# Pre-norm Mamba-2 layer with a LoRA expert block on one core: the order of matmuls over PSUM banks in the output projection and in the B and C projections

## The chip, the cores and the metric

One NeuronCore of a Trainium2 chip. The metric is the device time of one execution in microseconds (us). TensorE is called PE in the rows, VectorE DVE, ScalarE ACT, GpSimd POOL, SyncE SP.

## The reference

The input is 2 rows of 512 tokens with 512 features. Each row goes through a layernorm, a Mamba-2 block with 128 heads of 64 channels (8 groups of B and C, state 128, chunks of 128 tokens), a residual, a second layernorm and a linear layer with 8 LoRA experts, top 2.

```python
def block(x):                                   # per row, L = 512
    proj = x @ in_proj_w.T                      # gate 8192, hs 8192, B 8*128, C 8*128, dt 128
    hBC = silu(conv4(hs, B, C) + conv_b)        # 4 taps along the tokens, per channel
    dt = softplus(dt + dt_bias);  A_dt = -exp(A_log) * dt
    y = ssd_scan(hs * dt, A_dt, B, C) + D * hs  # diagonal part and carried state, in 4 chunks
    xg = y * silu(gate)
    xr = xg * rsqrt(mean(xg * xg over a group's 1024 channels) + eps)
    return (xr * norm_weight) @ out_proj_w.T    # 8192 -> 512
x = x + block(layernorm(x))
x = x + lora_experts(layernorm(x))
```

## The kernel before

The 8192 channels are cut in 64 tiles of 128 (two heads each), eight tiles to a normalisation group. For each of the two rows (`b`) the kernel runs a short stage over the 8 groups of B and C (`bc_steps`) and then a long one over the 64 tiles (`steps`). Each engine has its own program, written out by hand, and meets the others only through semaphores; the queues run in the order of the code. Each product of inputs is computed as three terms of rounded halves (hi times hi, hi times lo, lo times hi), each with its own weight load and 512 columns.

**The stage of B and C.** In step `j` PE multiplies group `g = j` (`project` twice: B, then C, 12 matmuls each, into the two banks of `BC_BANKS[j % 2]`: `bank_a` and `bank_b` for even `j`, `acc[2]` and `acc[3]` for odd `j`). Each of the two adds one to `bc_pe`. Behind that it transposes group `h = j - 2` and multiplies it with C (`G_BANKS`). ACT takes each bank out with the first tap of the convolution (L406, into `u` for B and into `u_c`, which the rows call `y`, for C), DVE adds three taps each (L624), and ACT applies silu (L433). ACT's order in a step is: both first taps of `g`, the rounded weights of `g + 2` (L412, in the last steps those of tile 0 and 1, L441), the copy `b_res` of `h` (L427), both silus of `g`. PE may start the product of `g` when the taps of `g - 2` are done (`bc_conv`).

In step `j = 1` PE transposes `dt_t` and `a_t` (`dt_transposes`, L837, inputs `sqacc` and `yg`), for ACT to copy (`dt_tok` L387, `a_tok` L389), and then sums them (`dt_sums`, L868, L871, L872), for which it waits for `dt_tables`, the second of these copies. ACT's exponentials (L391 to L393) wait for all three sums. At `j = NG + 1` PE starts the gate of tile 0, and waits for `bc_b_done`, the copy `b_res` of group 6.

**The stage of tiles.** In a step PE multiplies tile `tb`'s states, its diagonal part and its off-diagonal part, transposes tile `tx`, and then adds tile `tc`'s part to the output (`project_out`): four banks `acc[0]` to `acc[3]`, one for each 128 tokens, three terms each, 12 matmuls of 512 columns (L951 to L953). Behind them come the gate of tile `ta` (`bank_c`) and the hs of tile `tp` (`bank_a`), 12 matmuls each. The banks `acc` keep adding over the eight tiles of a group; DVE then takes them out (`join_group`, L659, one instruction for each bank), and the first tile of the next group waits for it bank by bank (`group_done`).

Of the kernel before, what the change touches and what calls it, by code (L numbers as in the profile page):

```python
# [11 lines left out]
P = 128  # L12


def preln_mamba2_moe_kernel(nc, x_d, wmain_d, wbc_d, wdt_d, par_d, bcpar_d, head_d, wo_d,
# [10 lines left out]
    NB, NT = x_d.shape[0], x_d.shape[1]  # L26
    T = NT * P
    HID = x_d.shape[3]
    KC = HID // P
    NTILE = wmain_d.shape[0]  # L30
    NG = wbc_d.shape[0]
# [12 lines left out]
    with ExitStack() as ctx:  # L44
        def sb(name, shape, dt=F32):
            return ctx.enter_context(nc.sbuf_tensor(name, shape, dt))

        def psum(name):
            return ctx.enter_context(nc.psum_tensor(name, [P, 512], F32))

        def sem(name):
            return ctx.enter_context(nc.semaphore(name))
# [25 lines left out]
        whi = sb("whi", [P, 2, 2, KC, P], F32R)  # L78
        wlo = sb("wlo", [P, 2, 2, KC, P], F32R)
        xhi = sb("xhi", [P, KC, T], F32R)  # L80
        xlo = sb("xlo", [P, KC, T], F32R)
# [59 lines left out]
        acc = [psum(f"acc{t}") for t in range(NT)]  # L141
# [5 lines left out]
        def head_column(table, tile, c, i):  # L147
            return table[:].rearrange("p c (r i g) -> p r c i g", r=NR, i=2)[:, tile.r, c, i, tile.g:tile.g + 1]

        s = {k: sem(k) for k in (  # L150
            "consts_in consts_pool consts_ready wdt_ready "
            "x_in0 x_in1 phase "
            "ln_stats ln_agg ln_var ln_rstd ln_xn ln_tr ln_hi ln_lo "
            "dt_pe dt_v dt_act dt_tr dt_tables dt_sums dt_done half_tanh fade_done "
            "bc_in0 bc_in1 bc_hi bc_lo bc_pe bc_u0 bc_conv bc_silu bc_tr bc_g bc_b_done bc_g_done "
            "w_in0 w_in1 wo_in0 wo_in1 w_hi w_lo wo_hi wo_lo "
            "hs_pe gate_pe tr_pe state_pe ydiag_pe yoff_pe out_pe ssq_pe "
            "u0 conv silu sgate fall_done mdone scratch_out sdo_in0 sdo_in1 fade_in0 fade_in1 "
# [5 lines left out]
        BC_BANKS = [(bank_a, bank_b), (acc[2], acc[3])]  # L164
# [20 lines left out]
        def at_least(eng, name, value):  # L185

            if value > 0:
                eng.wait_ge(s[name], value)

        def done(eng, name, i, each=1, part=None):  # L190

            if i >= 0:
                eng.wait_ge(s[name], i * each + (part or each))
# [626 lines left out]
        def _(pe):  # L820
            v = nc.tensor

            def split_product(out, lhi, llo, rhi, rlo, start=True, stop=True):

                terms = [(lhi, rhi), (lhi, rlo), (llo, rhi)]
                for k in range(KC):
                    for j, (a, c) in enumerate(terms):
                        last = v.matmul(out, a(k), c(k), start=start and k == 0 and j == 0,  # L828
                                        stop=stop and k == KC - 1 and j == 2)
                return last  # L830

            def project(bank, w_hi, w_lo):
                return split_product(bank[:], w_hi, w_lo, lambda k: xhi[:, k, :], lambda k: xlo[:, k, :])

            def transposes(src, dst):
                for k in range(4):
                    last = v.transpose(dst[:, k * P:(k + 1) * P], src[:, k * P:(k + 1) * P], ident)  # L837
                return last
# [3 lines left out]
            for b in range(NB):  # L842
# [6 lines left out]
                def project_hs(tp):  # L849
                    done(pe, "w_lo", tp.i)  # L850
                    project(bank_a, lambda k: whi[:, tp.q, 1, k, :], lambda k: wlo[:, tp.q, 1, k, :])\
                        .then_inc(s["hs_pe"], 1)

                def project_gate(ta):
                    project(bank_c, lambda k: whi[:, ta.q, 0, k, :], lambda k: wlo[:, ta.q, 0, k, :])\
                        .then_inc(s["gate_pe"], 1)

                def dt_transposes():
                    pe.wait_ge(s["dt_v"], b * 11 + 9)
                    transposes(dt_t[:], acc[1]).then_inc(s["dt_tr"], 1)  # L860
                    pe.wait_ge(s["dt_v"], b * 11 + 10)
                    transposes(a_t[:], acc[0]).then_inc(s["dt_tr"], 1)

                def dt_sums():
                    pe.wait_ge(s["dt_tables"], b * 2 + 2)

                    for c in range(NT):
                        last = v.matmul(bank_d[:, c * P:(c + 1) * P], a_tok[:, c, :], upto[:], start=True, stop=True)  # L868
                    last.then_inc(s["dt_sums"], 1)
                    a_flat = a_tok[:].rearrange("p c h -> p (c h)")  # L870
                    v.matmul(acc[1][:], after[:], a_flat, start=True, stop=True).then_inc(s["dt_sums"], 1)  # L871
                    v.matmul(bank_c[:], ones[:], a_flat, start=True, stop=True).then_inc(s["dt_sums"], 1)  # L872

                def bc(gp, g, h, j, half):
                    if g is not None:
                        pe.wait_ge(s["bc_lo"], b * NG + (g + 1))

                        if j >= 2:
                            pe.wait_ge(s["bc_conv"], (b * NG + (g - 1)) * 6)
                        for k, bank in enumerate(BC_BANKS[j % 2]):  # L880
                            project(bank, lambda kc: whi[:, j % 2, k, kc, :],
                                    lambda kc: wlo[:, j % 2, k, kc, :]).then_inc(s["bc_pe"], 1)
                            if j == 1 and k == 0:
                                dt_transposes()
                    if j == 1:
                        dt_sums()
                    if j == NG:

                        pe.wait_ge(s["bc_conv"], (b * NG + (NG - 1)) * 6)
                        project_hs(Tile(b, 0))  # L890
                    if j == NG + 1:

                        pe.wait_ge(s["bc_b_done"], b * NG + (NG - 1))
                        project_gate(Tile(b, 0))
                    if h is not None:
                        o = j % 2
                        pe.wait_ge(s["bc_silu"], (b * NG + h) * 2 + 1)

                        pe.wait_ge(s["dt_done"], b * 3 + 3)
                        at_least(pe, "bc_b_done", b * NG + h - 1)  # L900
                        transposes(hs[:, o, :], B_BANKS[o]).then_inc(s["bc_tr"], 1)
                        pe.wait_ge(s["bc_silu"], (b * NG + h) * 2 + 2)
                        at_least(pe, "bc_g_done", b * NG + h - 1)
                        for c in range(NT):
                            last = v.matmul(G_BANKS[o][:, c * P:(c + 1) * P], hs[:, o, c * P:(c + 1) * P],
                                            c_res[:, h, c * P:(c + 1) * P], start=True, stop=True)
                        last.then_inc(s["bc_g"], 1)
                bc_steps(b, bc)

                def project_input(tb):  # L910
# [29 lines left out]
                def project_out(tc):  # L940

                    done(pe, "wo_lo", tc.i)
                    done(pe, "y_lo", tc.i)
                    yhi, ylo = y_split[:, tc.q, 0], y_split[:, tc.q, 1]
                    wohi, wolo = wo_split[:, tc.q, 0], wo_split[:, tc.q, 1]
                    for t in range(NT):
                        tok = slice(t * P, (t + 1) * P)
                        if tc.g == 0 and tc.n:

                            done(pe, "group_done", tc.group - 1, NT, t + 1)  # L950
                        v.matmul(acc[t][:], yhi[:, tok], wohi, start=tc.g == 0, stop=False)  # L951
                        v.matmul(acc[t][:], yhi[:, tok], wolo, start=False, stop=False)  # L952
                        last = v.matmul(acc[t][:], ylo[:, tok], wohi, start=False, stop=tc.g == NG - 1)  # L953
                    last.then_inc(s["out_pe"], 1)

                def squares(tc):
# [8 lines left out]
                def step(tq, tp, ta, tx, tb, tc):  # L965
# [21 lines left out]
                    if tc:  # L987

                        if tc.n == 0:

                            pe.wait_ge(s["bc_conv"], (b * NG + NG) * 6)
                        project_out(tc)
                        if tc.g == NG - 1:
                            squares(tc)
# [18 lines left out]
            for lo, hi, products in small_banks:  # L1013
                for n in range(lo, hi):
                    row, t = divmod(n, NT)
# [4 lines left out]
                    for k in range(KC):  # L1020
                        last = v.matmul(products[:, n - lo], ffn_xt[row][:, k, t * P:(t + 1) * P],
                                        w_small[:, k, :], start=k == 0, stop=k == KC - 1)
# [16 lines left out]
            for n, row in enumerate(reversed(range(NB))):  # L1039
                pe.wait_ge(s["f_hw"], len(small_banks))  # L1040
                for t in range(NT):
                    last = v.transpose((acc[3], acc[0])[n][:, t * P:(t + 1) * P], hw[:, row * NT + t, :], ident)
# [72 lines left out]
```

## Time and profile before

| | |
|---|---|
| median of 3 runs | 1711.94 us (1707.36 to 1712.02) |
| the profiled execution | 1708.61 us, its span 1706.7 us |
| PE busy | 1641.2 us, 96% of the span |
| DVE, ACT, POOL busy | 83%, 64%, 40% |
| 512-column matmuls of the output projection | 1536 |
| 512-column matmuls of B and C | 384 |

The span is what the rows show; the execution has 1.9 us around it. A busy time of PE is a sum over instructions whose ends are modelled and which overlap, so the pace of its matmuls is read from the distance of their starts.

### The profile page before, as it was taken

The numbers are of one execution on the slowest core, as the hardware profiler recorded it, in microseconds if no ns is written. First come the engines' busy times: TensorE is split into PE (matmuls) and PEld (weight loads), VectorE is DVE, ScalarE is ACT, GpSimd is POOL, SyncE is SP. The second block draws the span as 40 slices with busy tenths as digits, with TensorE's granted clock in tenths as the row PEclk, the third lists the DMA queues.
The fourth block names the chain that finished last, engine by engine and source line by source line (L and its number), as shares of the span: only waits on it lengthen the run. The fifth ranks groups of instructions, "written<-read, shape, count | busy, mean of one in ns | idle before, by whom it ended". The sixth has DMA issues, their size and how long they took to land.

```text
span 1706.7 us, 29053 instructions
## 1 busy us (share of the span) xinstructions
PE 1641.2 (96%) x9720; PEld 1372.7 (80%) x9720; DVE 1416.8 (83%) x2400; ACT 1099.9 (64%) x2959; POOL 684.3 (40%) x424
## 2 busy tenths in 40 slices
PE   6989999999999999999788999999999999999977
PEld 5778888888888888887677888888888888888865
DVE  5888888888898889888678888888888888888885
ACT  4666666666667666766465666667666766666640
POOL 2324444344444444443323344434443444344330
PEclk9999999999999999999899999999999999999999
DMA  3344444444545444542124545444444444444311
GB/s 125 112 134 134 142 133 128 132 142 128 131 132 142 125 133 134 142 125 80 62 74 144 131 137 138 128 129 139 136 131 126 142 135 127 130 142 134 96 55 50
DMA packets 101507, 210.91 MB, mean 124 GB/s; under 512 B 13552, under 2 KB 30576, under 8 KB 101232
## 3 DMA queue, kind: packets, MB, share of 16 engines
q1 hardware_dynamic: 101360, 209.06, 42.0%
q8 instruction: 79, 1.29, 0.3%
q14 instruction: 68, 0.56, 0.1%
HBM read 205.87 MB, written 3.15 MB: 122 GB/s over the span
## 4 chain that ended last, share of the span: by engine, by line
PE 84%; DVE 11%; ACT 2%; issue 2%; DMA 0%; POOL 0%; POOLq 0%; DVEq 0%; ACTq 0%
PE bank_a L828 19%; PE bank_c L828 18%; PE acc L951 6%; PE acc L953 6%; PE acc L952 6%; PE bank_d L927 6%; PE bank_b L936 6%; PE bank_c L837 4%; PE acc L828 3%; PE bank_b L916 3%; DVE xacc L659 2%; DVE fall L668 2%; PE bank_c L916 1%; PE bank_b L828 1%; DVE state L651 1%
## 5 line engine op out<-in xcount | busy, mean ns | idle before, releaser
L331 POOL TENSOR_TENSOR wlo<-wraw,whi 128x1024 fp32r<-128x1024 f32 x128 | 304.3, 2377 | 803.0 <-PE bank_a L828 785.4
L668 DVE TENSOR_TENSOR_SCAN fall<-fade_row,ident 128x512 f32<-128x512 f32 x256 | 311.8, 1218 | 0.1
L610 DVE SCALAR_TENSOR_TENSOR u<-bank_a,par,u 128x511 f32<-128x511 f32 (+2 forms) x384 | 285.7, 744 | 0.3
L651 DVE SCALAR_TENSOR_TENSOR state<-state,chunk_decay,bank_b 128x64 f32<-128x64 f32 x512 | 121.0, 278 | 194.5 <-ACT state L467 189.8
L455 ACT ACTIVATE x_dec<-bank_c,decay 128x64 f32<-128x64 f32 x768 | 171.1, 322 | 95.8 <-PE bank_c L837 95.8
L455 ACT ACTIVATE x_dt<-bank_c,dt_tok 128x64 f32<-128x64 f32 x1024 | 227.6, 377 | 0.0
L828 PE MATMUL bank_a<-xhi,whi 128*128 128x512 f32 x544 | 213.3, 392 | 4.3 <-DVE y L624 4.3
L828 PE MATMUL bank_c<-xhi,whi 128*128 128x512 f32 x512 | 202.7, 396 | 11.3 <-ACT x_dt L455 11.3
L951 PE MATMUL acc<-wo_split,y_split 128*128 128x512 f32 x512 | 211.1, 412 | 1.7 <-DVE y_split L725 1.7
L828 PE MATMUL bank_a<-xhi,wlo 128*128 128x512 f32 x544 | 211.8, 389 | 0.0
L828 PE MATMUL bank_a<-xlo,whi 128*128 128x512 f32 x544 | 211.7, 389 | 0.0
L447 ACT ACTIVATE u<-bank_a,par 128x512 f32<-128x512 f32 x128 | 99.9, 780 | 158.0 <-PE bank_a L828 158.0
L828 PE MATMUL bank_c<-xlo,whi 128*128 128x512 f32 x512 | 200.7, 392 | 0.0
L828 PE MATMUL bank_c<-xhi,wlo 128*128 128x512 f32 x512 | 200.7, 392 | 0.0
L953 PE MATMUL acc<-wo_split,y_split 128*128 128x512 f32 x512 | 200.6, 392 | 0.0
L952 PE MATMUL acc<-wo_split,y_split 128*128 128x512 f32 x512 | 200.0, 391 | 0.0
L673 DVE TENSOR_TENSOR m_t<-fall,g_res 128x512 f32<-128x512 f32 x256 | 186.2, 728 | 4.5
L352 POOL TENSOR_TENSOR wo_split<-woraw,wo_split 128x512 fp32r<-128x512 f32 x128 | 165.7, 1294 | 9.9 <-ACT wo_split L471 9.9
L504 ACT ACTIVATE sg<-bank_c 128x512 f32<-128x512 f32 x128 | 76.6, 598 | 131.6 <-PE bank_c L828 131.5
L345 POOL TENSOR_TENSOR sqacc<-sqacc,sq 128x512 f32<-128x512 f32 x112 | 145.0, 1295 | 32.4 <-ACT sq L500 32.4
L927 PE MATMUL bank_d<-m_t,x_dt 128*64 128x128 f32 x2048 | 140.1, 279 | 0.0
L492 ACT ACTIVATE y_split<-yg,par 128x512 fp32r<-128x512 f32 x128 | 92.7, 724 | 71.9 <-DVE yg L713 71.9
(238 smaller groups left out, 3213.1 us busy)
## 6 DMA issues: line engine op xcount, KB each, us to landing
wraw<-in_wmain_dram SPq DMA_DIRECT2D x128, 512.0 KB, 4.0
fade_row<-fade_scratch SPq DMA_DIRECT2D x256, 256.0 KB, 4.3
woraw<-in_wo_dram SPq DMA_DIRECT2D x128, 256.0 KB, 3.0
sdo<-exp_acs_scratch SPq DMA_DIRECT2D x256, 96.0 KB, 4.1
wraw<-in_wbc_dram SPq DMA_DIRECT2D x16, 512.0 KB, 3.5
xacc<-in_x_dram SPq DMA_DIRECT2D x2, 1024.0 KB, 6.4
out_dram<-xacc SPq DMA_DIRECT2D x8, 256.0 KB, 2.0
c_res<-in_wbase_dram SPq DMA_DIRECT2D x1, 1024.0 KB, 5.5
```

What stands on the lines that cost most here:

```text
L331: v.tensor_tensor(wlo[:, tp.q].rearrange("p a k c -> p (a k c)"), wraw[:, tp.q, :], whi[:, tp.q].rearrange("p a k c -> p (a k c)").bitcast ...
L345: v.tensor_tensor(sqacc[:], sqacc[:], sq[:], ALU.add).then_inc(s["sq_acc"], 1)
L352: v.tensor_tensor(wo_split[:, tb.q, 1], woraw[:, tb.q, :], wo_split[:, tb.q, 0].bitcast(F32), ALU.subtract).then_inc(s["wo_lo"], 1)
L455: last = v.activation(out[:, c, ch], bank_c[:, c * P + i * HD:c * P + (i + 1) * HD], ACT.Copy, scale=head_column(table, tile, c, i))
L610: v.scalar_tensor_tensor(out=u[:, lag:T], in0=bank_a[:, 0:T - lag], scalar=hp[:, TAP3 - lag:TAP3 - lag + 1], in1=u[:, lag:T], op0=ALU.mult ...
L668: v.tensor_tensor_scan(fall[:, i], fade_row[:, ta.q, i], ident4[:], 0.0, ALU.mult, ALU.add)\
L673: v.tensor_tensor(m_t[:, ta.q, i], chunks(fall[:, i]), g_res[:, ta.g], ALU.mult)\
L828: last = v.matmul(out, a(k), c(k), start=start and k == 0 and j == 0, stop=stop and k == KC - 1 and j == 2)
L927: last = v.matmul(bank_d[i * HD:(i + 1) * HD, c * P:(c + 1) * P], x_dt[:, c, i * HD:(i + 1) * HD], m_t[:, tb.q, i, c, :], start=True, stop ...
L951: v.matmul(acc[t][:], yhi[:, tok], wohi, start=tc.g == 0, stop=False)
L952: v.matmul(acc[t][:], yhi[:, tok], wolo, start=False, stop=False)
L953: last = v.matmul(acc[t][:], ylo[:, tok], wohi, start=False, stop=tc.g == NG - 1)
```

## The change

The same matmuls with the same operands are issued in another order. In `project_out` the loop over the three terms is now the outer one and that over the four banks the inner one, so that the bank changes with every matmul. In the stage of B and C the two products of a group run interleaved, B and C matmul by matmul; both end together, one matmul apart, and `dt_transposes`, which stood between B and C of step 1, now stands behind both.

```diff
@@ -877,11 +877,15 @@
                         if j >= 2:
                             pe.wait_ge(s["bc_conv"], (b * NG + (g - 1)) * 6)
-                        for k, bank in enumerate(BC_BANKS[j % 2]):
-                            project(bank, lambda kc: whi[:, j % 2, k, kc, :],
-                                    lambda kc: wlo[:, j % 2, k, kc, :]).then_inc(s["bc_pe"], 1)
-                            if j == 1 and k == 0:
-                                dt_transposes()
+                        for kc in range(KC):
+                            for i, (w, x) in enumerate(((whi, xhi), (whi, xlo), (wlo, xhi))):
+                                for k, bank in enumerate(BC_BANKS[j % 2]):
+                                    last = v.matmul(bank[:], w[:, j % 2, k, kc, :], x[:, kc, :],
+                                                    start=kc == 0 and i == 0, stop=kc == KC - 1 and i == 2)
+                                    if kc == KC - 1 and i == 2:
+                                        last.then_inc(s["bc_pe"], 1)
+                        if j == 1:
+                            dt_transposes()
                     if j == 1:
                         dt_sums()
                     if j == NG:
@@ -943,14 +947,13 @@
                     done(pe, "y_lo", tc.i)
                     yhi, ylo = y_split[:, tc.q, 0], y_split[:, tc.q, 1]
                     wohi, wolo = wo_split[:, tc.q, 0], wo_split[:, tc.q, 1]
-                    for t in range(NT):
-                        tok = slice(t * P, (t + 1) * P)
-                        if tc.g == 0 and tc.n:
-
-                            done(pe, "group_done", tc.group - 1, NT, t + 1)
-                        v.matmul(acc[t][:], yhi[:, tok], wohi, start=tc.g == 0, stop=False)
-                        v.matmul(acc[t][:], yhi[:, tok], wolo, start=False, stop=False)
-                        last = v.matmul(acc[t][:], ylo[:, tok], wohi, start=False, stop=tc.g == NG - 1)
+                    for j, (y, w) in enumerate(((yhi, wohi), (yhi, wolo), (ylo, wohi))):
+                        for t in range(NT):
+                            if tc.g == 0 and tc.n and j == 0:
+
+                                done(pe, "group_done", tc.group - 1, NT, t + 1)
+                            last = v.matmul(acc[t][:], y[:, t * P:(t + 1) * P], w, start=tc.g == 0 and j == 0,
+                                            stop=tc.g == NG - 1 and j == 2)
                     last.then_inc(s["out_pe"], 1)
```

On PE, step 1 of B and C stands so before, from the last matmul of B on (the names `sqacc` and `yg` are `dt_t` and `a_t`, `acc` any of the four banks):

```order
L828 MATMUL acc<-xhi,wlo 128x512
L837 MATMUL acc<-ident,sqacc 128x128 x4
L837 MATMUL acc<-ident,yg 128x128 x4
L828 MATMUL acc<-xhi,whi 128x512
L828 MATMUL acc<-xlo,whi 128x512
L828 MATMUL acc<-xhi,wlo 128x512
```

After the change the same place, from the middle of the interleaved products to the sums, stands so:

```order
L883 MATMUL acc<-xhi,wlo 128x512 x2
L837 MATMUL acc<-ident,sqacc 128x128 x4
L837 MATMUL acc<-ident,yg 128x128 x4
L868 MATMUL bank_d<-upto,a_tok 128x128 x4
L871 MATMUL acc<-a_tok,after 128x512
L872 MATMUL bank_c<-a_tok,ones 128x512
```

What moved: the eight transposes now stand directly ahead of the sums, with no product of C between them.

On PE, a product of an even step (group 0, 2, 4 or 6) after the change begins so:

```order
L883 MATMUL bank_a<-xhi,whi 128x512
L883 MATMUL bank_b<-xhi,whi 128x512
L883 MATMUL bank_a<-xlo,whi 128x512
L883 MATMUL bank_b<-xlo,whi 128x512
L883 MATMUL bank_a<-xhi,wlo 128x512
L883 MATMUL bank_b<-xhi,wlo 128x512
```

Before, twelve into `bank_a` came ahead of twelve into `bank_b`; now the last of `bank_a` comes one matmul ahead of the last of `bank_b`.

## Rows read from the trace of the kernel before

**Rows 1.** The page: span, busy times, and the chain that ended last.

```profile
span 1706.7 us, 29053 instructions
PE 1641.2 (96%) x9720; PEld 1372.7 (80%) x9720; DVE 1416.8 (83%) x2400; ACT 1099.9 (64%) x2959; POOL 684.3 (40%) x424
PE 84%; DVE 11%; ACT 2%; issue 2%; DMA 0%; POOL 0%; POOLq 0%; DVEq 0%; ACTq 0%
```

**Rows 2.** Waits of PE: who for whom: us in total, times, longest.

```profile
PE bank_c L828 <- ACT x_dt L455: 11.3, 4, 3.4
...
PE acc L951 <- DVE y_split L725: 1.7, 2, 0.9
```

**Rows 3.** Timeline of PE, one output projection: start, duration, instruction.

```profile
971.84 0.47 PE L951 MATMUL acc<-wo_split,y_split 128*128 128x512 f32 x1
972.15 0.39 PE L952 MATMUL acc<-wo_split,y_split 128*128 128x512 f32 x1
...
974.67 0.39 PE L828 MATMUL bank_c<-xhi,whi 128*128 128x512 f32 x1
```

**Rows 4.** Timeline of PE, gate into bank_c and hs into bank_a.

```profile
963.15 0.39 PE L828 MATMUL bank_c<-xhi,whi 128*128 128x512 f32 x1
...
965.65 0.39 PE L828 MATMUL bank_c<-xhi,wlo 128*128 128x512 f32 x1
965.88 0.39 PE L828 MATMUL bank_a<-xhi,whi 128*128 128x512 f32 x1
```

**Rows 5.** Timeline, DVE and PE, where one group ends and the next begins.

```profile
204.56 2.72 DVE L659 SCALAR_TENSOR_TENSOR xacc<-acc,rms,xacc 128x512 f32<-128x512 f32 x4
...
208.92 0.48 PE L951 MATMUL acc<-wo_split,y_split 128*128 128x512 f32 x1
```

**Rows 6.** Timeline, PE and ACT, step 1 of B and C in row 0.

```profile
28.22 0.60 PE L837 MATMUL acc<-ident,sqacc 128*128 128x128 f32 x4
...
29.35 0.59 ACT L389 ACTIVATE a_tok<-acc 128x512 f32<-128x512 f32 x1
...
29.96 1.28 ACT L391 ACT_TABLE_LOAD   x1
...
31.86 1.05 PE L868 MATMUL bank_d<-upto,a_tok 128*128 128x128 f32 x8
```

**Rows 7.** The chain, with time, from the sums to step 4.

```profile
34.67 0.60 ACT exp_acs L391
...
54.01 3.00 PE bank_a L828 x12
```

**Rows 8.** Timeline of ACT, first taps of B (u) and C (y), b_res: steps 4 and 7, b_res of 8.

```profile
59.84 0.76 ACT L406 ACTIVATE u<-bank_a,bcpar 128x512 f32<-128x512 f32 x1
60.50 0.77 ACT L406 ACTIVATE y<-bank_b,bcpar 128x512 f32<-128x512 f32 x1
...
78.16 0.76 ACT L406 ACTIVATE u<-acc,bcpar 128x512 f32<-128x512 f32 x1
80.23 0.78 ACT L406 ACTIVATE y<-acc,bcpar 128x512 f32<-128x512 f32 x1 [1.31 <-PE acc L828]
...
84.99 0.58 ACT L427 ACTIVATE b_res<-bank_c 128x512 f32<-128x512 f32 x1
```

**Rows 9.** Timeline of the weight loads, gate of tile 0, both rows.

```profile
85.62 0.19 PEld L828 LDWEIGHTS bank_c<-xhi,whi 128*128 128x128 f32 x1 [0.20 <-ACT b_res L427]
...
905.67 0.19 PEld L828 LDWEIGHTS bank_c<-xhi,whi 128*128 128x128 f32 x1 [0.18 <-ACT b_res L427]
```

**Rows 10.** The chain, with time: gates of tiles 1 and 2, row 0.

```profile
96.51 3.02 PE bank_c L828 x12
...
107.54 0.04 issue
107.59 4.61 PE bank_c L828 x12
```

**Rows 11.** A stretch after a wait: busy times, PE's granted clock, DMA.

```profile
44.00:48.00 4.00, 3.90 (x11) 3.17 (x12) 3.97 (x4) 3.39 (x5) 1.02 (x1) 0.61 0.43 131
```

## The prediction

> **What bounds the kernel now.** I read the page first, then the waits of PE, then the timeline around the changed places, and the chain there. The page says PE: busy 1641.2 of 1706.7 us, and 84% of the chain that ended last is PE [rows 1]. The waits say that this is no average over stages: over 128 tiles PE waits four times for ACT's `x_dt` (11.3 us) and twice for `y_split` ahead of the output projection (1.7 us) [rows 2], all at the starts of the two rows' tile stages. In the steady tiles nothing keeps PE waiting. So two things can change the time: the pace at which PE issues a 512-column matmul, and the few places outside the steady tiles where PE waits.
>
> **The pace.** The change puts neighbouring matmuls into different banks. If a matmul into the bank of its predecessor paid for that, the trace of before would show it where the bank does change. The gate and the hs of a tile are twelve matmuls into `bank_c` and twelve into `bank_a`. From the first start of the gate to the first of hs it is 965.88 - 963.15 = 2.73 us for twelve, 227.5 ns each, eleven of them within the bank; the step from `bank_c` to `bank_a` is 965.88 - 965.65 = 0.23 us, the same to the 10 ns of the row [rows 4]. The output projection already changes bank after every third: from its second start to the first of the gate behind it are 11 steps, four of them to another bank, in 974.67 - 972.15 = 2.52 us, 229.1 ns each [rows 3]; nothing is faster there. (Its first step is 0.31 us: it comes behind another kind of matmul, and the change leaves that alone.) New changes of bank: in the output projection 11 within a tile for 3, so 8 x 128 = 1024; in B and C 23 within a group for 1, so 22 x 16 = 352; 1376 in all. The number of matmuls and of weight loads (9720 each [rows 1]) stays. I cost the alternation at **0**. Its bounds: the streaming of 512 columns at the upper clock of 2.4 GHz would take 213.3 ns, so at most 227.5 - 213.3 = 14.2 ns could be won at each, 1376 x 14.2 = 19.5 us. On the other side, if all of the 2.52 - 11 x 0.2275 = 0.018 us that the projection has over the pace of the gate came from its four changes of bank, 4.4 ns each, the new ones would cost 1376 x 4.4 = 6.1 us. The step from `bank_c` to `bank_a` is nearest to what is new, and it speaks for 0.
>
> **The output projection's waits.** It ends when it ended, and `out_pe` comes with its last matmul as before. What could hurt is the first tile of a group: it used to need `acc[3]` only at its tenth matmul, and now at its fourth. DVE's four joins run from 204.56 to 207.28, and the first matmul into `acc` starts at 208.92 [rows 5]: all four banks are free 1.64 us ahead of the first. Cost 0, and 1.64 us of cover for it; the other groups have the same distances.
>
> **Step 1 of B and C.** The transposes of `dt_t` and `a_t` stand behind twelve more matmuls: 2.73 us later [rows 4]. ACT's second copy ended at 29.35 + 0.59 = 29.94 [rows 6] and will end at 32.67. PE's sums started at 31.86 [rows 6]; PE has the same work ahead of them in either order, so it would be ready for them at 31.86 again, but now waits for the copy. With the 0.04 us that such a wait takes to be let through (the row "issue" ahead of a gate [rows 10]) they start at 32.71: **0.85 us late**. Behind PE in its queue stands everything: the sums, then the product of step 2. Behind the sums ACT has the exponentials, and the chain runs from `exp_acs` at 34.67 over ACT and DVE to the product of step 4, which PE starts at 54.01, when DVE's taps let it [rows 7]; it is all one chain, and each part of it moves by 0.85 us. ACT's table load for the exponentials (29.96, 1.28 us [rows 6]) follows the copy and would end at 33.95, against 35.52 for the exponential: still hidden. Row 1 has the same order, so 2 x 0.85 = **1.7 us**.
>
> **The end of B.** In a step B's bank was full twelve matmuls ahead of C's; now one. In step 7 ACT took B's first tap at 78.16, while PE filled C's bank, and C's at 80.23, as soon as PE let it [rows 8]. Now B is ready at 80.23 - 0.23 = 80.00, and ACT's two first taps follow each other in 60.50 - 59.84 = 0.66 us [rows 8]: C's at 80.66, 0.43 us late. DVE's taps, the silus and ACT's next copy follow at that distance. In steps 5 and 6 this is hidden, as PE needs the taps of group g only for the product of g + 2; in step 4 ACT came only after both products anyway. In step 8 it isn't: ACT's `b_res` of group 6, at 84.99 [rows 8], stands behind the silus of group 7, and the gate of tile 0 waits for it: the weight load had been idle 0.20 and 0.18 us for it in the two rows [rows 9]. There is no slack, so the gate starts **0.43 us late** in each row, and behind it PE's tile stage: 0.9 us.
>
> Here a rule of the Trainium skill speaks against the change. Perfetto Trace Analysis, Matmuls, says that independent groups of matmuls should rotate through banks so that taking one out overlaps with the matmuls of the next. The order before does that for B and C; the new one takes it away in all 16 steps. By the rule each could cost 0.43 us, 6.9 us in all; the rows above show a cover in all but the last step of a row, where the trace agrees with the rule.
>
> **The sum.** 0 + 0 + 1.7 + 0.9 = +2.6 us on the profiled execution's 1708.61 us (span 1706.7 and 1.9 around it): 1711.2 us. That execution lies 3.3 us below the median of the runs, on which the same sum gives 1714.5. I take the middle, **1713 us**, 0.15% slower than before. A measurement of this kernel can tell about 0.3% (5.1 us) from no change: forecast within it.
>
> **The rivals.**
> 1. *The bank was a price after all.* It could be that a handover costs a little each time, and only a stream that never stays in a bank is rid of it. For it: 227.5 ns is 14.2 over the streaming alone. Against it: the steps to another bank are no shorter [rows 3, 4]. Price -19.5 + 2.6 = -17 us: 1696. In a sentence of its own: TensorE: Matmul & The Clock Gate, "Wait — 56ns, not 53.3ns?", gives 215.7 ns for 512 columns back to back when warm; by it the gain would be 1376 x 11.8 = 16 us.
> 2. *A change of bank costs something* (ends slower). Place: the output projection of every tile, which is on PE's chain without cover. Price up to 4.4 ns each, 6.1 + 2.6 = 8.7 us: 1720. It decides from (5.1 - 2.6) / 1376 = 1.8 ns for each. For it: 229.1 against 227.5 ns [rows 3, 4]. Against it: `bank_c` to `bank_a` in 0.23.
> 3. *The clock falls more often, or less.* At 44 to 48 us, behind a wait, the granted clock was 0.61 of full [rows 11]; a gate that ran partly at the lower level of 1.2 GHz took 4.61 us where another took 3.02 [rows 10], so 1.6 us for each such fall. PE gets one new wait of 0.85 and one of 0.43 in each row, and the old ones shift. One or two falls more or fewer: +-3.2 us, 1710 to 1716; this alone does not decide, with the runs' own spread it may pass 0.3%.
> 4. *The waits are hidden anyway*: if the copy of step 1 or `b_res` had slack that I don't see, +0 to +1: 1711.
>
> **How the numbers follow.** Forecast with rivals 3 and 4: 0.80, of which 0.06 ends over +0.3%, as 2.6 + 3.2 us would, and 0.01 under -0.3%. Rival 1: 0.07. Rival 2: 0.13, of which 0.04 stays under 1.8 ns and so within. Faster 0.08, within 0.73 + 0.04 = 0.77, slower 0.06 + 0.09 = 0.15. Range: the runs before span 4.7 us; down 1706 for the forecast without its cost and with falls fewer, up 1721 for rival 2 with its full price. Rival 1 stays out.
>
> **What would show it.** Start distances of the new output projection's matmuls stay 227 to 229 ns, the whole of one from first start to the gate's behind it 2.83 us; 213 to 216 would prove rival 1, 231 or more rival 2. `y_skip` and `group_done` show no new waits at the projection. At step 1 PE waits for ACT's `a_tok`, and the sums start at about 32.7; the wait of PE's weight load for `b_res` grows from 0.2 to about 0.6 us. The product of step 4 starts at about 54.9, the gate of tile 0 at about 86.9. The prediction is wrong if the pace of the 512-column matmuls moved by 2 ns or more, or if the projection at a group's start waits for the joins.

## The result and the profile after

The changed kernel takes 1715.3 us (median of 10 runs, 1714.33 to 1716.49), beside 1711.34 us for the kernel before in the same series (10 runs, 1707.36 to 1713.12). The ratio is 1.0028, with a 95% interval of 1.0018 to 1.0037: slower, by 4.0 us, where +2.6 had been summed up. It lies in the stated range and inside the 0.3% that was called "within", though the upper end of the interval is past it.

The page of the changed kernel, as in [rows 1], and its group of the output projection (section 5: busy, mean ns of one, idle before):

```profile
span 1713.0 us, 29053 instructions
PE 1645.6 (96%) x9720; PEld 1375.5 (80%) x9720; DVE 1417.2 (83%) x2400; ACT 1100.2 (64%) x2959; POOL 684.1 (40%) x424
PE 84%; DVE 12%; ACT 2%; issue 2%; DMA 0%; POOL 0%; POOLq 0%; DVEq 0%; ACTq 0%
L955 PE MATMUL acc<-wo_split,y_split 128*128 128x512 f32 x1536 | 384.7, 399 | 1.7 <-DVE y_split L725 1.7
```

The number of instructions is the same, and of the shares of the chain only DVE's moved (12% for 11%). The profiled span is 6.3 us longer, more than the 4.0 us between the medians; the runs of the kernel before differ among each other by almost as much.

The waits of PE, as in [rows 2]:

```profile
PE bank_c L828 <- ACT x_dt L455: 11.3, 4, 3.3
...
PE acc L955 <- DVE y_split L725: 1.7, 2, 0.9
PE bank_d L868 <- ACT a_tok L389: 1.5, 2, 0.7
...
PE bank_c L828 <- ACT b_res L427: 0.9, 2, 0.4
```

Two waits are new, both in the stage of B and C: 1.5 us for `a_tok` and 0.9 us for `b_res`, one of each in each row. The output projection waits for nothing that it didn't wait for before.

One output projection of the changed kernel and the first matmul of the gate behind it, beside [rows 3]:

```profile
989.00 3.00 PE L955 MATMUL acc<-wo_split,y_split 128*128 128x512 f32 x12
991.83 0.39 PE L828 MATMUL bank_c<-xhi,whi 128*128 128x512 f32 x1
```

From first start to the gate's it is 2.83 us, in both kernels. Over all the projections of the two traces, the steps at the lower clock left out, a matmul follows the one before it after 229.2 ns on average before and after.

The timeline of PE and ACT in step 1 of B and C, beside [rows 6]:

```profile
30.91 0.60 PE L837 MATMUL acc<-ident,sqacc 128*128 128x128 f32 x4
...
32.03 0.59 ACT L389 ACTIVATE a_tok<-acc 128x512 f32<-128x512 f32 x1
...
32.68 1.16 PE L868 MATMUL bank_d<-upto,a_tok 128*128 128x128 f32 x8 [0.74 <-ACT a_tok L389]
```

The sums start at 32.68 for 31.86. The chain behind them, beside [rows 7]:

```profile
35.59 0.60 ACT exp_acs L391
...
54.93 0.47 PE bank_a L883
```

`exp_acs` starts 0.92 us late for 0.82 at the sums. The weight load of the first sum, which before ran at 31.63, ahead of the sums, now waits for `a_tok` as well and starts at 32.68, and the eight small sums take 1.16 us for 1.05. Then the product of step 4 starts 54.93 - 54.01 = 0.92 us late.

ACT's first taps in step 7 and `b_res`, beside [rows 8], and the weight loads of tile 0's gate, beside [rows 9]:

```profile
80.90 0.78 ACT L406 ACTIVATE u<-acc,bcpar 128x512 f32<-128x512 f32 x1 [1.31 <-PE acc L883]
81.57 0.77 ACT L406 ACTIVATE y<-acc,bcpar 128x512 f32<-128x512 f32 x1
...
86.32 0.58 ACT L427 ACTIVATE b_res<-bank_c 128x512 f32<-128x512 f32 x1
```

```profile
86.95 0.19 PEld L828 LDWEIGHTS bank_c<-xhi,whi 128*128 128x128 f32 x1 [0.63 <-ACT b_res L427]
...
910.15 0.19 PEld L828 LDWEIGHTS bank_c<-xhi,whi 128*128 128x128 f32 x1 [0.64 <-ACT b_res L427]
```

C's first tap is 81.57 - 80.23 = 1.34 us late: 0.92 that came from step 1 and 0.42 from B and C ending together. The gate of tile 0 starts 86.95 - 85.62 = 1.33 us late. Up to this point the working of the prediction can be laid over the trace: 1.28 us had been summed up for a row.

Then comes what the sum did not hold. The chain of the changed kernel at the gates of tiles 1 and 2, first of row 0, then of row 1:

```profile
97.84 4.61 PE bank_c L828 x12
...
110.54 4.40 PE bank_c L828 x12
...
921.05 4.50 PE bank_c L828 x12
...
933.61 4.60 PE bank_c L828 x12
```

The kernel before has 3.02 and 4.61 us for the two gates of row 0 [rows 10]. This is its chain at the two of row 1:

```profile
916.60 4.61 PE bank_c L828 x12
...
929.29 3.02 PE bank_c L828 x12
```

Before, two of four gates ran partly at the lower clock, now all four: 18.11 us for 15.26, +2.85. What the trace of the changed kernel says of the clock there, and the one before at the second of these gates in row 1 (columns: length, PE busy, granted clock, DMA share, GB/s):

```profile
97.00:102.00 5.00, 4.16 (x11) 0.66 0.77 253
110.00:116.00 6.00, 5.46 (x17) 0.72 0.24 89
920.00:925.00 5.00, 3.95 (x11) 0.66 0.78 260
933.00:939.00 6.00, 5.39 (x17) 0.72 0.25 96
```

```profile
930.00:936.00 6.00, 6.00 (x35) 1.00 0.15 53
```

Row 0's late steps (1.33 us), row 1's (1.43) and the gates (2.85) make 5.6 of the 6.3 us between the two spans. Row 1's are read from the starts in the two traces: its first product of B and C starts 3.05 us late against before and its gate of tile 0 4.48.

Two more falls, one in each kernel, nearly cancel between the rows. In the changed kernel the clock was 0.62 of full from 814 to 818 us, at the end of row 0, and one output projection took 4.33 us where the one behind it took 3.00; the start of row 1 was 1.6 us later by it. In the kernel before it was 0.60 from 835 to 840, at the start of row 1, which cost it 1.5 us that the changed kernel didn't lose. Of what remains, 0.4 us come behind the gates of row 1.

### The profile page after: what moved, and what is told of

Same layout as the page of the kernel before. It is cut to its first block, busy times and chain, and to the rows that moved or that the text cites. A ratio compares the mean times of both kernels' runs of the same rounds, so it can differ in the third digit from the quotient of the medians.

```text
span 1713.0 us, 29053 instructions
## 1 busy us (share of the span) xinstructions
PE 1645.6 (96%) x9720; PEld 1375.5 (80%) x9720; DVE 1417.2 (83%) x2400; ACT 1100.2 (64%) x2959; POOL 684.1 (40%) x424
## 4 chain that ended last, share of the span: by engine, by line
PE 84%; DVE 12%; ACT 2%; issue 2%; DMA 0%; POOL 0%; POOLq 0%; DVEq 0%; ACTq 0%
PE acc L955 20%; PE bank_c L828 18%; PE bank_a L828 18%; PE bank_d L931 6%; PE bank_b L940 6%; PE bank_c L837 4%; PE bank_b L920 3%; DVE xacc L659 2%; DVE fall L668 2%; PE acc L883 2%; PE bank_c L920 1%; PE acc L828 1%; PE bank_a L883 1%; DVE state L651 1%; PE bank_b L883 1%
## 5 line engine op out<-in xcount | busy, mean ns | idle before, releaser
L955 PE MATMUL acc<-wo_split,y_split 128*128 128x512 f32 x1536 | 384.7, 399 | 1.7 <-DVE y_split L725 1.7
L955 PEld LDWEIGHTS acc<-wo_split,y_split 128*128 128x128 f32 x1536 | 280.2, 189 | 56.4 <-issue 2.5
L828 PE MATMUL bank_c<-xhi,whi 128*128 128x512 f32 x512 | 203.9, 398 | 12.2 <-ACT x_dt L455 11.3
L828 PE MATMUL bank_a<-xhi,whi 128*128 128x512 f32 x512 | 199.8, 390 | 0.0
L828 PE MATMUL bank_a<-xlo,whi 128*128 128x512 f32 x512 | 199.3, 389 | 0.0
L828 PE MATMUL bank_a<-xhi,wlo 128*128 128x512 f32 x512 | 199.3, 389 | 0.0
L441 ACT ACTIVATE whi<-wraw 128x1024 fp32r<-128x1024 f32 x128 | 134.9, 1054 | 0.0
```

What stands on the lines that cost most here:

```text
L441: v.activation(whi[:, tq.q].rearrange("p a k c -> p (a k c)"), wraw[:, tq.q, :], ACT.Copy).then_inc(s["w_hi"], 1)
L955: last = v.matmul(acc[t][:], y[:, t * P:(t + 1) * P], w, start=tc.g == 0 and j == 0, stop=tc.g == NG - 1 and j == 2)
```

## The experiments

Each was timed beside the kernel before on the same chip, in three series. The kernel before had a median of 1711.97 us (35 runs) beside the first four, 1711.31 (24 runs) beside the next four and 1712.26 (23 runs) beside the last three.

**The output projection alone.** The kernel before with the second hunk of the diff and nothing else.

> The kernel before with only the output projection changed (terms outside, banks inside). Theory A (the order of the B and C stage and clock falls made the 4 us; a change of bank costs nothing): ratio to before 1.000 within 0.1%, starts of the projection's matmuls 227 to 229 ns apart, B and C stage unmoved. Theory B (each of the 1376 new changes of bank costs a little, up to (6.3 - 2.7) / 1376 = 2.6 ns by the two profiled spans): 1024 of them are here, +2.7 us, ratio 1.0016.

Measured: 1711.47 us, ratio 0.9998 (0.9989 to 1.0008). A projection with a new bank at every matmul, and the gate behind it, in its chain:

```profile
943.00 2.75 PE acc L951 x12
945.75 2.72 PE bank_c L828 x12
```

In the kernel before, the projection at the same tile begins and the gate behind it starts at

```profile
938.08 0.24 PE acc L951
...
940.83 2.72 PE bank_c L828 x12
```

2.75 us as well, with three changes of bank inside. The changed kernel has it too:

```profile
943.99 2.75 PE acc L955 x12
```

The 1024 new changes of bank in this part cost nothing that shows. Theory B falls by its own number, though not by far: +2.7 us lies at 1.0016, outside the interval.

**One bank only.** The changed kernel with the output projection written to a single bank, which leaves out the separate sums of the four blocks of tokens:

```diff
-                            last = v.matmul(acc[t][:], y[:, t * P:(t + 1) * P], w, start=tc.g == 0 and j == 0,
-                                            stop=tc.g == NG - 1 and j == 2)
+                            last = v.matmul(acc[0][:], y[:, t * P:(t + 1) * P], w, start=tc.g == 0 and j == 0 and t == 0,
+                                            stop=tc.g == NG - 1 and j == 2 and t == NT - 1)
```

> The changed kernel, but all twelve matmuls of a tile's output projection go to the one bank acc[0], so it has no change of bank at all; the sums of four token blocks are added up in it and the joins of the other three banks take out old values, so the output is not the reference's. Theory A: the same time as the changed kernel, 4 us over before, and start distances of 227 to 229 ns as there. Theory B: 11 changes a tile fewer at 2.6 ns, -3.7 us against the changed kernel.

Measured: 1715.87 us, ratio 1.0022 (1.0013 to 1.0031). It keeps the changed kernel's loss, without a change of bank in the projection. Two projections of it in the chain:

```profile
966.29 2.74 PE acc L955 x12
...
977.79 2.77 PE acc L955 x12
```

So twelve matmuls take 2.75 us with 0, 3 or 11 changes of bank among them. The rival of a gain and the rival of a loss by banks are both out.

**The transposes alone.** In the kernel before:

```diff
                             project(bank, lambda kc: whi[:, j % 2, k, kc, :],
                                     lambda kc: wlo[:, j % 2, k, kc, :]).then_inc(s["bc_pe"], 1)
-                            if j == 1 and k == 0:
-                                dt_transposes()
+                        if j == 1:
+                            dt_transposes()
```

> The kernel before with only the eight transposes of step 1 moved behind the product of C. Theory A: sums of step 1 start 0.85 us late in each row behind a wait for a_tok, b_res wait of the gate of tile 0 unchanged; +1.8 us, with clock falls moved by up to 1.6 us each either way. Theory B gives the same 1.8 here, as nothing of it is a bank; what it tells apart is whether this edit alone brings the new clock falls (two to three of 1.6 us each, +5 in all) or not.

Measured: 1714.4 us, ratio 1.0015 (1.0006 to 1.0023), +2.4 us, where 1.8 were expected with the clock aside. The same wait stands there without any bank changed:

```profile
34.41 1.16 PE L868 MATMUL bank_d<-upto,a_tok 128*128 128x128 f32 x8 [0.74 <-ACT a_tok L389]
```

It also had the further falls: in the profiled execution its gates of tiles 1 and 2 took 4.61 and 4.49 us in row 0, 4.61 and 4.61 in row 1.

**The changed kernel with the transposes in the middle.**

```diff
                         for kc in range(KC):
+                            if j == 1 and kc == KC // 2:
+                                dt_transposes()
                             for i, (w, x) in enumerate(((whi, xhi), (whi, xlo), (wlo, xhi))):
...
-                        if j == 1:
-                            dt_transposes()
```

> The changed kernel with the eight transposes of step 1 put back in the middle, behind half of the interleaved products. Theory A: the wait for a_tok is gone, only the 0.4 us of b_res in each row stay: +0.9 us over before, clock falls aside (1.6 us each). Theory B: +0.9 and 1376 changes at 2.6 ns, +4.5 us.

Measured: 1714.15 us, ratio 1.0014 (1.0005 to 1.0022), +2.2 us, between the two theories. The wait for `a_tok` is gone and the one for `b_res` (0.9 us in all) is still there. The remaining 1.3 us can be falls: all four gates of its profiled execution took 4.36 to 4.61 us. Alone this run wouldn't decide.

**Late first tap.** PE's order is the old one, and ACT waits for both products:

```diff
-                            act.wait_ge(s["bc_pe"], (b * NG + g) * 2 + (k + 1))
+                            act.wait_ge(s["bc_pe"], (b * NG + g) * 2 + 2)
```

> The kernel before, PE's order untouched; only ACT's first tap of B now waits until the product of C is done too, as the interleaving makes it do within 0.23 us. If the 0.4 us in each row come from taking out B late, and not from the banks: PE waits for b_res ahead of the gate of tile 0 for 0.9 us in the two rows together or a little more (0.66 us late instead of 0.43: up to 1.3), +0.9 to +1.3 us over before, clock falls aside; with a second clock fall in each row's first gates as in the changed kernel, +2 to +4. If the banks made it: no change.

Measured: 1714.71 us, ratio 1.0015 (1.0003 to 1.0028), its 12 runs spread from 1708.55 to 1716.42. The weight loads of tile 0's gate:

```profile
90.75 0.19 PEld L828 LDWEIGHTS bank_c<-xhi,whi 128*128 128x128 f32 x1 [0.84 <-ACT b_res L427]
...
909.98 0.19 PEld L828 LDWEIGHTS bank_c<-xhi,whi 128*128 128x128 f32 x1 [0.85 <-ACT b_res L427]
```

0.64 and 0.67 us more than in [rows 9], with every product in its own bank as before: the `b_res` wait comes from when B is taken out, and ACT's two taps follow each other in 0.66 us. The wait accounts for 1.3 of the 3.4 us. For the rest there is the clock: its mean was 0.9881 in these runs beside 0.9893 in those of the kernel before, though the profiled execution has only two slow gates of four, as before.

**Without the `b_res` wait.** The kernel with the transposes in the middle, and tile 0's gate behind group 7's transposes and product:

```diff
-                    if j == NG + 1:
-
-                        pe.wait_ge(s["bc_b_done"], b * NG + (NG - 1))
-                        project_gate(Tile(b, 0))
                     if h is not None:
...
                         last.then_inc(s["bc_g"], 1)
+                    if j == NG + 1:
+
+                        pe.wait_ge(s["bc_b_done"], b * NG + (NG - 1))
+                        project_gate(Tile(b, 0))
```

> The changed kernel with the transposes of step 1 in the middle, and with the gate of tile 0 issued behind the transposes and the product of group 7 instead of ahead of them, so that it no longer stands behind a wait for b_res. Theory A: the last step cost of the order is gone, so 0 to -1 us against before, clock falls aside. If the cost is a pace of the alternating banks, it stays at +2 to +3 us over before.

Measured: 1712.81 us, ratio 1.0007 (0.9991 to 1.0024), 12 runs from 1706.61 to 1716.90. All matmuls in question alternate between banks, and the median is 1.5 us over the kernel before, in an interval that holds no change. With both waits out, what is left isn't to be told from noise. The expectation (0 to -1 us) isn't confirmed to its size.

The falls didn't go with the waits. In its chain the gates of tile 1 ran at the lower clock from end to end, in row 0 and in row 1:

```profile
100.72 5.49 PE bank_c L828 x12
...
919.89 5.49 PE bank_c L828 x12
```

That is 2.5 us over the 3.02 of a gate at the full clock, where the falls counted so far cost up to 1.6. The mean clock of its runs was 0.9878, nearly as low as the changed kernel's 0.9874.

**Matmuls in the idle places.** To see what the clock costs, PE is given work that nobody reads while it waits for `x_dt` ahead of the gates of tiles 1 and 2:

```diff
+                    if ta and ta.n in (1, 2):
+                        pe.wait_ge(s["bc_conv"], (b * NG + NG) * 6)
+                        for _ in range(16 - 4 * ta.n):
+                            v.matmul(acc[3][:], xhi[:, 0, 0:P], xhi[:, 0, :], start=True, stop=True)
                     if ta and ta.n:

                         done(pe, "x_dt_done", tx.i)
```

In the kernel before:

> The kernel before, with matmuls that nobody reads (12 of 512 columns into a free bank ahead of the wait for x_dt of tile 1's gate, 8 ahead of tile 2's, in each row), so that PE isn't idle there. If the clock falls in the gates because PE was idle ahead of them: no gate at the lower level, each of the four 2.7 to 3.0 us, about -3.2 us for two falls of 1.6 us. If the falls come whatever PE does: no change, or slower by what the extra matmuls hold up.

Measured: 1708.98 us, ratio 0.9984 (0.9971 to 0.9998). In the changed kernel:

> The same extra matmuls in the changed kernel. If the part of its loss that the late sums and b_res (2.6 us) don't cover is more falls in these gates, it gains more here than the kernel before does (up to four falls of 1.6 us, -6 us against the changed kernel), and then stands 2.6 us, within 0.5, over the kernel before with the same extra matmuls. If there is another cost, it stands at 4 us over it.

Measured: 1707.69 us, ratio 0.9983 (0.9975 to 0.9992). The chain of the two at the gates of tiles 1 and 2 of row 0, the kernel before with the extra matmuls first, then the changed one:

```profile
99.83 3.02 PE bank_c L828 x12
...
110.91 3.02 PE bank_c L828 x12
```

```profile
97.92 3.04 PE bank_c L828 x12
...
109.02 3.02 PE bank_c L828 x12
```

No gate of either profiled execution ran at the lower clock any more, in row 1 neither. The gates themselves didn't move against their stage: in row 0 that of tile 1 starts 10.9 us after that of tile 0 with the extra matmuls (88.93 to 99.83) and without (85.62 to 96.51). What changed ahead of them is PE's wait for `x_dt`, 2.1 us in all for 11.3. The changed kernel gained 0.45% by this (1.0028 to 0.9983, 7.7 us, from different series), the kernel before 0.16%. That much shows that idle time of PE ahead of the gates is what lets the clock fall in them. But the second half of the expectation failed: the changed kernel should then have stood 2.6 us over the other, and it stands 1.3 us below it by the medians, 0.8 by the means, a difference that the spread of the runs (1704.64 to 1713.09 for the kernel before with the extra matmuls) doesn't tell from none. Its two late steps are still in its waits, with the 1.5 and 0.9 us from above.

What differs is the clock elsewhere. The mean granted clock was 0.9928 in the runs of the changed kernel with the extra matmuls and 0.9908 in those of the other: 0.0020 of 1708 us is 3.4 us less lost to the clock, against 2.6 for the late steps, which makes -0.8, and their means (1708.4 and 1709.2) differ by that. In their profiles the difference is at the start (1.00 against 0.97 of the full clock up to 60 us), at the turn from row 0 to row 1 and in the tail (0.92 against 0.89 from 800 to 845 us, and 0.89 against 0.87 from 1640 to 1705). The runs at a clock of 0.994 are 1707.78, 1707.92 and 1709.68 us for the changed kernel and 1704.64 and 1704.67 for the other: where the listed clock is equal, the change costs about 3 us or more. Why the clock fell less elsewhere in the changed kernel is open.

**A version that is faster.** The waits of the kernel before point at another place: PE waits at step 4 of B and C for the taps, because DVE does 6 us of fade instructions ahead of them (43.87 to 49.84 in row 0). This is the wait in the kernel before:

```profile
PE bank_a L828 <- DVE y L624: 4.3, 2, 2.9
```

The instructions were spread over steps 3, 4 and 5 of the kernel before (`part` 0 is the two instructions that make `sg`, 1 the reciprocal, 2 the product):

```diff
-                    if j == 1:
-                        fade_rows()
+                    if j in (3, 4, 5):
+                        fade_rows(j - 3)
```

> The kernel before with DVE's four fade instructions (5.9 us, all in step 1) spread over steps 3, 4 and 5, where DVE has about 2 us to spare in each. PE's wait for the taps at the product of step 4 (1.45 and 2.88 us in the two rows) goes, and no other takes its place unless the reciprocal (3.3 us) is more than step 4 can hide. If that wait is on the path: -3 to -5.5 us, ratio 0.997 to 0.998. If the time lost there comes back at the end of the stage (fade rows needed by the first tile, taps late): no change.

Measured: 1704.17 us, ratio 0.9957 (0.9942 to 0.9973), 7.1 us below the kernel before and more than the 3 to 5.5 that were expected. Its chain at step 4 of row 0, where [rows 7] had the product at 54.01:

```profile
50.16 0.89 PE acc L908 x8
51.05 2.75 PE bank_a L831 x12
```

The product follows the work of step 3 without a wait. It starts 2.96 us earlier, twice the 1.45 us that PE had waited there: the fall of [rows 11] ahead of that wait is gone too, with 1.00 of the full clock up to 60 us for 0.97. Together with tile 0's gate behind group 7:

> The one before together with the gate of tile 0 issued behind the transposes and the product of group 7. It removes the 0.2 us wait for b_res in each row and gives DVE its last copy 3 us sooner: 0.4 to 1 us better than with the fade instructions alone, -4 to -6 us against the kernel before, clock falls aside. If the clock falls more often instead, nothing or +1.6 us.

Measured: 1701.73 us, ratio 0.9947 (0.993 to 0.9964), the lowest median here, 9.6 us below the kernel before. Against the run before it, 7 and 6 runs that overlap (1701.12 to 1706.12, 1700.26 to 1705.48) don't show what the gate's place adds. Adding the extra matmuls to that:

> The kernel before with the fade instructions spread, the gate of tile 0 behind group 7, and the extra matmuls. Gains add up if they are independent: -9.5 us of the first two and -3 for two falls, 1699, ratio 0.993. If its gates already fall less often, nothing more.

Measured: 1702.81 us, ratio 0.9955 (0.994 to 0.9969). Nothing more; the expected 0.993 was missed. It isn't for want of slow gates: the profiled execution without the extra matmuls had two of four (4.32 and 4.61 us), as the kernel before has, and the one with them has none. The mean clock was 0.9912 with them and 0.9907 without, so the clock as a whole hardly gained. Why the falls won back at the gates don't show in the time is open.

## Why the prediction was right, and what it left out

The forecast (within 0.3%, slower by 2.6 us) held, and the two late steps that it was added up from came where and nearly as large as it said. That it stayed under 0.3% (5.1 us) is in part luck: 1.4 of the 4.0 us are not in the sum, and one more fall of 1.6 us would have taken it past.

- **The pace: right.** It was costed at 0 from one step between two banks. Twelve matmuls of the projection took 2.75 us with 0, 3 and 11 changes, 2.83 us to the gate as predicted, and the output projection alone was timed at 0.9998.
- **The projection's waits: right.** No new wait at it. Its 1.64 us of cover at a group's start is still there: the joins of [rows 5] end at 210.23 in the changed kernel, and the first matmul into `acc` starts at 211.87.
- **Step 1: right, too small by 0.07.** Predicted 0.85 us in a row at the sums and behind; measured 0.82 at the sums and 0.92 behind them. What was left out is that the first sum, once it waits, waits for its weights as well. Putting the transposes in the middle of the product removed the wait.
- **The end of B: right.** Predicted 0.43, measured 0.41; the gate of tile 0 was put at 86.9 and came at 86.95. The late first tap alone brought the wait into the old order. The Trainium skill's rule on rotating groups through banks (Perfetto Trace Analysis, Matmuls) held where it was said to, in the last step of each row, and no wait from it shows in the others.
- **The sum: too small, most likely by the clock.** The two steps are 2.6 to 2.8 us, the medians differ by 4.0 and the profiled spans by 6.3. Rival 3 named the place and the price (1.6 us for a gate at the lower clock, one or two more or fewer), but the forecast put its mean at nothing, as if it were as likely to win as to lose. It lost: the mean granted clock of its runs was 0.9894 for the kernel before (82 runs of the three series) and 0.9874 for the changed one (10 runs). The difference of 0.0020 stands for 0.0020 x 1712 = 3.4 us of PE's work at most. With the late steps that would be 6 us, more than the 4.0 measured, so part of it lies where PE would have waited anyway.
- **The start point.** The middle between the profiled execution and the median was taken, 1713 us. The rivals were not put on the same start: without its cost the forecast is 1710.4, from which rival 1 would give 1693 and not 1696. From the median of 1711.34 the same sum gives 1713.9, and 1.4 us are missing to 1715.3.

What stays open is why the changed kernel falls more often. Three kernels that have one of the two late steps alone had mean clocks of 0.9870 (transposes), 0.9881 (late tap) and 0.9882 (interleaved with the transposes in the middle), the output projection alone 0.9894, the one with a single bank there 0.9875. So the falls don't need the new changes of bank: two of these kernels have none. They came with a moved timing of the stage of B and C. They don't need the two waits either, as the kernel without the `b_res` wait has neither and a clock of 0.9878. But neither how the instant of a gate's start decides about it, nor whether other shifts of the same size would do the same, was tried.

## What to carry to other kernels

Before reordering matmuls for the sake of their banks, look in the trace for a place where the bank changes already, and read the step there: here one row said that there was nothing to win. What an interleaving does cost is when its results come: two products that end together hand their readers everything late, so ask of each reader what it does until then and who stands behind it. And in a kernel bound by PE, a shift of some tenths of a us should be priced with the clock as well, not only with its length: here no fall stood behind the new waits themselves, but behind the old waits for `x_dt` it came at four gates where it had come at two.

## What was not expected of the hardware

- A fall of the clock cost nothing where PE had a wait behind it. In the kernel before, the product of step 3 in row 0 ran partly at 0.61 of the clock [rows 11], and PE's wait behind it was 1.45 us there for 2.88 in row 1, where that product ran at the full clock. The fall took the time out of the wait. The changed kernel has it the other way round: full clock and a wait of 2.86 us in row 0, 0.58 of the clock from 869 to 873 us and a wait of 1.20 in row 1.
- A gate behind such a wait cost anything from 3.02 us through 4.4 to 4.6 to 5.49, with the same twelve matmuls, by how much of it ran at the lower clock.
- The extra matmuls in PE's idle places, 20 in each row, which compute nothing, made the kernel before faster by 0.16% and the changed one by 0.45%.
- Executions of one kernel differ by up to 10 us: the 12 runs of the kernel without the `b_res` wait went from 1706.61 us at a mean clock of 0.990 to 1716.90 at 0.986. The six slower runs all had 0.986 or 0.987, the six faster ones 0.988 to 0.990. In the changed kernel with the extra matmuls (1707.42 to 1711.62 us, 0.991 to 0.994) the two hardly go together.
